# Second attention of a two-layer fusion model on eight cores: who copies the projected chunks, and how the query columns are cut

## The chip, the cores and the metric

One Trainium2 chip, all 8 cores. Each core runs the same program on its own share of the data, with no exchange between cores. The metric is the device time of the slowest core in microseconds. TensorE multiplies matrices into PSUM, VectorE and ScalarE work on PSUM and SBUF, POOL works on SBUF alone, SP issues DMAs.

## What is computed

The reference is a stack of five steps on 4 images of 56 x 56 tokens with 64 channels and 32 text tokens: a windowed attention, an attention with 4 heads, an expert layer, a second attention with 8 heads, and a last expert layer. The second attention is the part that matters here:

```python
def _L1_attn_ref(x, Wqkv, bqkv, W0, b0):
    b, n, d = x.shape                       # 4, 3168, 64
    h = Wqkv.shape[1] // (3 * d)            # 8 heads
    qkv = x @ Wqkv + bqkv
    q, k, v = jnp.reshape(qkv, (3, b, n, d, h))
    score = jnp.einsum('bnqh,btqh->bnth', q, k) * d ** (-0.5)
    attn = jax.nn.softmax(score, axis=1)
    av = jnp.einsum('bnnh,bnqh->bnqh', attn, v)
    out = av.reshape(b, n, d * h) @ W0 + b0
    return out
```

Only the diagonal of the attention is used, and the softmax runs over the queries: for each key the kernel needs the maximum and the sum of exponentials over all 3168 queries, and the score of the key with its own query. All else of the scores is thrown away.

## The kernel before

The program runs phases one after another: the windowed attention, the first attention, the first expert layer, then `phase_c` (the second attention's scores) and `phase_d` (the rest). The change touches the constants ahead of the phases, `phase_c`, and the list of rows in `shares` that `phase_c` gathers.

`phase_c` gathers 17 x 128 rows of x (L1588), turns them, and works through 8 heads, G = 0 to 7. For a head, TensorE projects 2 x 544 columns of queries and 544 of keys in 12 chunks of 136 columns, each three matmuls of fp32 (L1464, shown as six in the trace) into one PSUM bank; a chunk is copied to SBUF, `yq` or `yk`, with a scale (L1622). POOL then splits the copies into a main and a rest part, `stackk` and `stackq` (L1596 to L1601), and makes the product `prod` for the diagonal (L1604). For head 0 the copies and splits are made ahead of the loop, on ScalarE and VectorE.

The keys of a head lie in 13 row tiles of 128 (the last has 96). For a row tile the 3 x 1056 queries are cut into 8 parts of 3 x 132 = 396 columns (`KC`), two of which make a unit: two PSUM banks, four matmuls (two halves, two parts q that add up, L1484). For a unit VectorE takes the negated maximum over the 792 scores (L1574), ScalarE the exponential in place with a running sum (L1651, which leaves a second instruction that reads the accumulator). A tile has four units, u0 to u3.

The order is written out by hand in `ITEMS` and is the same on TensorE, VectorE and ScalarE, each of which works its queue in order. After u1 and after u3 of the first six tiles stands a chunk of the next head; the last head has none. After u1 of the last four tiles stands a "diagonal", some matmuls of one column (L1473) that VectorE copies out (L1582). Items take turns in four places of two PSUM banks each:

```python
r = place % RC * 2
place += 1
if r in held:
    await_read(*held[r])
held[r] = (G, (kind, n))
```

`await_read` (L1488) makes TensorE wait until the item four places before has been read: a unit by its exponential, a diagonal by VectorE's copy, a chunk by ScalarE's copy. Before the first chunk of a head ScalarE waits until POOL has made the product and the stacks of the head before (L1612 to L1616). At the start of a head TensorE waits for the stacks (L1528), and POOL waits for the last diagonal before the product (L1603).

Of the kernel before, what the change touches and what calls it, by code (L numbers as in the profile page):

```python
# [19 lines left out]
ALU = mybir.AluOpType  # L20
# [5 lines left out]
C = 64  # L26
# [354 lines left out]
QC = 3 * P  # L381
KC = 396
KU = 454
# [14 lines left out]
XT = 4 * NG // P  # L398
CH = 132
QCHUNKS = 2 * GI // CH  # L400
PJ = 136
NCHUNKS = 3 * NG // PJ
UT = QCHUNKS // 2
RC = 4
# [994 lines left out]
def phase_c(nc, io, x_tm, xqkv, nmx_all, es_all, diag_all, ident, ones, wv, b0, bg, bd3, iota8, later):  # L1399


    with ExitStack() as ctx:
# [42 lines left out]
        UH = RT * UT  # L1445
        off = lambda c: c // (QCHUNKS // 2) * NG + c % (QCHUNKS // 2) * CH

        with nc.Block() as block:
# [10 lines left out]
            def _(pe):  # L1459
# [17 lines left out]
                def unit(buf, n, r):  # L1477
                    t, u = divmod(n, UT)
                    w = P if t < RT - 1 else RLAST
                    for q in range(2):  # L1480
                        rows = stackq[:, buf, q, :].rearrange("p (j n) -> p j n", j=3)
                        for half in range(2):
                            c = 2 * u + half
                            last = pe.matmul(pb[0:w, r + half, 0:KC], stackk[:, buf, t * P:t * P + w], rows[:, :, off(c):off(c) + CH],  # L1484
                                             start=(q == 0), stop=(q == 1))
                    last.then_inc(s_full, 1)
# [60 lines left out]
            def _(dve):  # L1547

                for c in range(NCHUNKS):
                    dve.wait_ge(y_ready, c + 1)  # L1550
                    if c < QCHUNKS:
                        cols = slice(c * PJ, (c + 1) * PJ)
                        whole = yq[:, :, cols]
                        first, second = (stackq[:, 0, q, :].rearrange("p (j n) -> p j n", j=3)[:, :, cols] for q in range(2))
                        lanes = slice(0, P)
                    else:
                        cols = slice((c - QCHUNKS) * PJ, (c - QCHUNKS + 1) * PJ)
                        whole = yk[:, :, cols]
                        first = second = stackk[:, 0, :].rearrange("p (j n) -> p j n", j=3)[:, :, cols]
                        lanes = slice(C, P)  # L1560
                    dve.tensor_copy(first, whole).then_inc(first_ready, 1)
                    dve.wait_ge(first_ready, c + 1)
                    dve.tensor_tensor(second[lanes], whole[lanes], first[lanes].bitcast(F32), ALU.subtract).then_inc(first_stacked, 1)  # L1563
                place = 0
                for G in range(H1):
                    for kind, n in ITEMS:
# [4 lines left out]
                        if kind == "unit":  # L1571
                            w = P if n // UT < RT - 1 else RLAST
                            dve.wait_ge(s_full, G * UH + n + 1)
                            dve.tensor_reduce(nmx_all[0:w, G, n:n + 1], pb[0:w, r:r + 2, 0:KC],  # L1574
                                              AX.XY, ALU.max, negate=True).then_inc(max_done, 1)
                        elif kind == "diagonal":
# [33 lines left out]
            def _(act):  # L1610
                def chunk(G, c, bank):
                    if c == 0:  # L1612
                        wait(act, prod_ready, G)
                        wait(act, stacked, G - 1)
                        if G == 1:
                            act.wait_ge(first_stacked, NCHUNKS)  # L1616
                    act.wait_ge(pj_full, G * NCHUNKS + c + 1)
                    if c < QCHUNKS:
                        dst, scale = yq[:, :, c * PJ:(c + 1) * PJ], float(C ** -0.5)
                    else:  # L1620
                        dst, scale = yk[:, :, (c - QCHUNKS) * PJ:(c - QCHUNKS + 1) * PJ], 1.0
                    act.activation(dst, pb[:, bank, 0:3 * PJ].rearrange("p (j i) -> p j i", j=3), ACT.Copy, scale=scale).then_inc(y_ready, 1)  # L1622
# [18 lines left out]
                for G in range(H1):  # L1641
                    for kind, n in ITEMS:
                        if kind == "chunk" and G == H1 - 1:
                            continue
                        r = place % RC * 2
                        place += 1
                        if kind == "unit":
                            w = P if n // UT < RT - 1 else RLAST
                            act.wait_ge(max_done, G * UH + n + 1)
                            block_of = pb[0:w, r:r + 2, 0:KC]  # L1650
                            act.activation(block_of, block_of, ACT.Exp, bias=nmx_all[0:w, G, n:n + 1],  # L1651
                                           accum_out=es_all[0:w, G, n:n + 1]).then_inc(exp_done, 1)
                        elif kind == "chunk":
                            chunk(G + 1, n, r)

# [347 lines left out]
def shares():  # L2003
# [4 lines left out]
    for b in range(NB):  # L2008
        (qb, q0), (kb, k0), (vb, v0) = (begin(which, b) for which in range(3))
        for half in range(2):  # L2010
# [55 lines left out]
            wanted = []  # L2066
            for x, rows in ((qb, [q0 + i for i in mine]), (qb, [q0 + i for i in rest]),
                            (kb, [k0 + i for i in mine]), (vb, [v0 + i for i in mine])):
                rows = rows + rows[:NG - GI]
                wanted += [row_at[x, row] for row in rows]  # L2070
# [88 lines left out]
```

## Time and profile before

| What | Value |
|---|---|
| timed runs | median 1821.87 us of 3 (1815.01 to 1823.46) |
| profiled execution, span of the slowest core (core 5) | 1819.8 us |
| TensorE busy | 1618.1 us (89%) |
| VectorE busy | 1297.5 us (71%) |
| ScalarE busy | 1055.4 us (58%) |
| POOL busy | 428.8 us (24%) |
| stretch of the second attention's scores on core 5 | 1256 to 1712 us |

Times are microseconds from the span's start. A group of instructions is named by line, engine, operation and the tiles that it writes and reads. Busy time counts overlapping instructions once, so that it is less than their count by their mean. The idle time of an engine before a group is put down to the instruction that ended it. The granted clock is the share of TensorE's full 2.4 GHz that it was given.

### The profile page before, as it was taken

How to read it: one execution, taken by the hardware profiler on the slowest of the kernel's cores; microseconds unless marked ns; L12 is line 12 of the kernel's file. 1: busy time of each engine (PE TensorE's matmuls, PEld its weight loads, DVE VectorE, ACT ScalarE, POOL GpSimd, SP SyncE). 2: the span in 40 equal slices, each digit the busy share in tenths (PEclk: the TensorE clock that was granted, in tenths of full speed). 3: DMA queues.
4: the chain of work that ended last, by engine and by line, in shares of the span. 5: the costliest groups of instructions: out<-in, count | busy, mean ns of one | idle time of the engine just before them, and what ended most of it. 6: DMA issues, size and time to landing. Idle time of an engine off the chain costs nothing. (4 is left out here: it accounts for less than half of the span.)

```text
span 1819.8 us, 33869 instructions; the slowest of 8 cores (1779.1 to 1819.8 us)
## 1 busy us (share of the span) xinstructions
PE 1618.1 (89%) x10281; PEld 939.8 (52%) x10281; DVE 1297.5 (71%) x2317; ACT 1055.4 (58%) x2033; POOL 428.8 (24%) x344
## 2 busy tenths in 40 slices
PE   3888879996899999999999779937999999999968
PEld 3666656541233433333432545427788777887522
DVE  6999955466898899999880235415888888889834
ACT  3444444330466666666668323405999999999630
POOL 5666631112001000000000233151431343313111
PEclk9999975555699999999999877766999999999858
DMA  6000002787411100000000000010000000000000
GB/s 65 2 2 2 2 18 54 126 141 125 73 33 36 40 1 1 2 1 1 2 1 1 1 1 6 6 36 1 1 1 1 2 1 1 1 1 1 1 1 10
DMA packets 49310, 36.55 MB, mean 20 GB/s; under 512 B 32397, under 2 KB 44400, under 8 KB 49073
## 3 DMA queue, kind: packets, MB, share of 16 engines
q1 hardware_dynamic: 46466, 28.44, 9.1%
q0 software_dynamic: 2352, 5.93, 1.5%
q8 instruction: 93, 1.52, 0.3%
q14 instruction: 79, 0.65, 0.1%
q10 hardware_dynamic: 320, 0.00, 0.0%
HBM read 21.39 MB, written 12.98 MB: 19 GB/s over the span
## 5 line engine op out<-in xcount | busy, mean ns | idle before, releaser
L918 DVE TENSOR_REDUCE t_mx<-t_ps 128x1 f32<-128x454 f32 (+1 forms) x784 | 452.0, 623 | 68.6 <-PE t_ps L735 51.5
L1031 ACT ACTIVATE rows<-t_ps 128x768 f32<-128x768 f32 (+3 forms) x550 | 363.9, 711 | 153.3 <-PE t_ps L751 147.9
L1574 DVE TENSOR_REDUCE nmx_all<-c_ps 128x1 f32<-128x792 f32 (+1 forms) x416 | 382.9, 977 | 68.2 <-PE c_ps L1484 68.2
L1651 ACT ACTIVATE c_ps<-c_ps,nmx_all 128x792 f32<-128x792 f32 (+1 forms) x416 | 371.4, 904 | 37.2 <-DVE nmx_all L1574 32.9
L1484 PE MATMUL c_ps<-c_stackq,c_stackk 128*128 128x396 f32 (+1 forms) x1664 | 371.9, 361 | 7.5 <-DVE c_stackk L1563 5.1
L1484 PEld LDWEIGHTS c_ps<-c_stackq,c_stackk 128*128 128x128 f32 (+1 forms) x1664 | 277.2, 187 | 68.1 <-issue 60.2
L735 PE MATMUL t_ps<-Ks,Qs 96*128 96x454 bf16 (+1 forms) x784 | 283.3, 382 | 19.8 <-issue 9.3
L751 PE MATMUL t_ps<-Qs,Ks 99*128 99x384 bf16 (+3 forms) x1100 | 244.7, 305 | 8.0 <-ACT rows L1031 3.5
L763 PE MATMUL t_ps<-rows,V 128*17 128x384 f32 (+3 forms) x2200 | 207.5, 447 | 1.3 <-ACT rows L1031 1.3
L735 PEld LDWEIGHTS t_ps<-Ks,Qs 96*128 96x128 bf16 x784 | 70.9, 98 | 187.1 <-issue 170.7
L751 PEld LDWEIGHTS t_ps<-Qs,Ks 99*128 99x128 bf16 (+1 forms) x1100 | 95.7, 99 | 128.5 <-issue 78.1
L1376 POOL MEMSET f_rh<- 1x3584 f32 x1 | 3.1, 3076 | 429.4 <-POOLq L576 429.4
L1464 PE MATMUL c_ps<-xqkv,XH 65*128 65x136 f32 x576 | 95.9, 310 | 4.0 <-ACT xqkv L1630 4.0
L190 PE MATMUL a_p_vw<-a_w,a_vexp 128*128 128x128 f32 x588 | 78.6, 287 | 18.0 <-POOL a_vexp L316 18.0
L1464 PEld LDWEIGHTS c_ps<-xqkv,XH 65*128 65x128 f32 x576 | 81.5, 209 | 24.2 <-issue 23.6
L316 POOL TENSOR_TENSOR a_kexp<-a_kv,a_mask 128x896 f32<-128x896 f32 x42 | 71.8, 1709 | 75.8 <-DVE a_kv L261 75.6
L1651 ACT ACTIVATION_READ_ACCUMULATOR c_ps<-c_ps,nmx_all 128x1 f32 (+1 forms) x416 | 88.3, 212 | 0.0
L190 PEld LDWEIGHTS a_p_vw<-a_w,a_vexp 128*128 128x128 f32 x588 | 71.6, 198 | 28.4 <-issue 28.4
L763 PEld LDWEIGHTS t_ps<-rows,V 128*17 128x17 f32 (+1 forms) x2200 | 38.1, 95 | 78.3 <-issue 78.3
L316 POOL TENSOR_TENSOR a_vexp<-a_kv,a_mask 128x896 f32<-128x896 f32 x42 | 71.8, 1709 | 8.8 <-POOL a_kexp L316 8.5
L650 POOL DMA_INDIRECT G<-h_rows,row_of x28 | 27.0, 964 | 147.8 <-DMA h_rows<-rows 141.0
L278 DVE TENSOR_TENSOR a_prob<-a_prob,a_stat 128x256 f32<-128x256 f32 x42 | 56.9, 1355 | 4.6 <-DVE a_stat L277 0.5
(241 smaller groups left out, 1920.9 us busy)
## 6 DMA issues: line engine op xcount, KB each, us to landing
Ks<-k_parts SPq DMA_DIRECT2D x18, 396.0 KB, 13.4
h_rows<-rows SPq DMA_DIRECT2D x6, 768.0 KB, 4.9
XH<-in_x SPq DMA_DIRECT2D x3, 729.0 KB, 13.6
k_parts<-XH SPq DMA_DIRECT2D x3, 612.0 KB
k_parts<-XH SPq DMA_DIRECT2D x3, 576.0 KB
v_rows<-V SPq DMA_DIRECT2D x2, 850.0 KB, 20.7
Qs<-q_parts SPq DMA_DIRECT2D x18, 80.0 KB, 2.8
Qs<-q_parts SPq DMA_DIRECT2D x6, 208.0 KB, 7.5
```

The costliest lines, as they stand in the source:

```text
L190: last = pe.matmul(p_vw[:, w // 4, w % 4 * P:(w % 4 + 1) * P], vexp[:, g % 2, w, :, :].rearrange("p h k -> p (h k)"), w2[:].rearrange("p t ...
L278: dve.tensor_tensor(rows_of(g), rows_of(g), wide(2), ALU.mult).then_inc(p_ready, 1)
L316: pool.tensor_tensor(dst[:, g % 2], kv[:, g % 2, which, :].rearrange("p (w k) -> p w k", k=WT).unsqueeze(2).to_broadcast([P, HW, NH, WT]), ...
L735: pe.matmul(pb[:, bank, 0:k1 - k0], Qs[0:ROWS, h, t * P:(t + 1) * P], K[0:ROWS, h, k0:k1], start=True, stop=True).then_inc(mu_full, 1)
L751: last = pe.matmul(pb[0:m, h, 0:w], K[0:M0 + 3, h, s * P:s * P + m], Qs[0:M0 + 3, h, col:col + w], start=True, stop=True)
L763: last = pe.matmul(pb[32 * h:32 * h + D0 + 1, 4, 0:w], values[0:m, s, h, :], prob[0:m, s % 2, h, 0:w], start=(s == 0), stop=(s == NT - 1), ...
L918: dve.tensor_reduce(mx[:, t % 2, h, k:k + 1], pb[:, 5 + n % RING, 0:min(KU, N - k * KU)], AX.X, ALU.max, negate=True).then_inc(mu_free, 1)
L1031: act.activation(prob[0:m, s % 2, 2 * pair:2 * pair + 2, 0:w], pb[0:m, 2 * pair:2 * pair + 2, 0:w], ACT.Exp).then_inc(p_full, 1)
L1464: last = pe.matmul(pb[:, bank, part * PJ:(part + 1) * PJ], wh[:, G, part, :], xqkv[:, col:col + PJ], start=True, stop=True)
L1484: last = pe.matmul(pb[0:w, r + half, 0:KC], stackk[:, buf, t * P:t * P + w], rows[:, :, off(c):off(c) + CH], start=(q == 0), stop=(q == 1))
L1574: dve.tensor_reduce(nmx_all[0:w, G, n:n + 1], pb[0:w, r:r + 2, 0:KC], AX.XY, ALU.max, negate=True).then_inc(max_done, 1)
L1651: act.activation(block_of, block_of, ACT.Exp, bias=nmx_all[0:w, G, n:n + 1], accum_out=es_all[0:w, G, n:n + 1]).then_inc(exp_done, 1)
```

## The change

The copies of chunks for heads 1 to 7 move from ScalarE to VectorE, with their waits: VectorE makes them, at the same place in the order, as a multiplication by the scale. ScalarE keeps the chunks of head 0. The 1056 queries of a third are now cut into parts of 152, that is 6 of 152 and a last one of 144; a unit is two parts, so that u0, u1 and u2 have 2 x 456 = 912 columns and four matmuls, and u3 has one part with 432 columns, one bank and two matmuls. For this the queries stand without a gap in the gathered rows. The number of units, the order of the items and the four places stay.

```diff
--- before.py
+++ after.py
@@ -379,7 +379,6 @@
 G0 = 4
 D0 = C // G0
 QC = 3 * P
-KC = 396
 KU = 454
 NU = -(-N // KU)
 RING = 3
@@ -396,11 +395,12 @@
 RT = -(-3 * NG // P)
 RLAST = 3 * NG - (RT - 1) * P
 XT = 4 * NG // P
-CH = 132
-QCHUNKS = 2 * GI // CH
+CH = 152
 PJ = 136
+PROJECTED = 2 * NG // PJ
 NCHUNKS = 3 * NG // PJ
-UT = QCHUNKS // 2
+UT = 4
+KW = 3 * CH
 RC = 4
 DIAG = ((0, 4), (4, 7), (7, 10), (10, RT))
 
@@ -1443,7 +1443,8 @@
                 if u == 1 and t >= RT - len(DIAG):
                     ITEMS.append(("diagonal", t - RT + len(DIAG)))
         UH = RT * UT
-        off = lambda c: c // (QCHUNKS // 2) * NG + c % (QCHUNKS // 2) * CH
+        places = lambda u: [(at, min(CH, 2 * GI - at)) for at in range(2 * u * CH, min(2 * (u + 1) * CH, 2 * GI), CH)]
+        block_of = lambda w, r, u: pb[0:w, r:r + 2, 0:KW] if len(places(u)) == 2 else pb[0:w, r, 0:3 * places(u)[0][1]]
 
         with nc.Block() as block:
             @block.sync
@@ -1479,9 +1480,8 @@
                     w = P if t < RT - 1 else RLAST
                     for q in range(2):
                         rows = stackq[:, buf, q, :].rearrange("p (j n) -> p j n", j=3)
-                        for half in range(2):
-                            c = 2 * u + half
-                            last = pe.matmul(pb[0:w, r + half, 0:KC], stackk[:, buf, t * P:t * P + w], rows[:, :, off(c):off(c) + CH],
+                        for half, (at, n_q) in enumerate(places(u)):
+                            last = pe.matmul(pb[0:w, r + half, 0:3 * n_q], stackk[:, buf, t * P:t * P + w], rows[:, :, at:at + n_q],
                                              start=(q == 0), stop=(q == 1))
                     last.then_inc(s_full, 1)
 
@@ -1548,19 +1548,31 @@
 
                 for c in range(NCHUNKS):
                     dve.wait_ge(y_ready, c + 1)
-                    if c < QCHUNKS:
+                    if c < PROJECTED:
                         cols = slice(c * PJ, (c + 1) * PJ)
                         whole = yq[:, :, cols]
                         first, second = (stackq[:, 0, q, :].rearrange("p (j n) -> p j n", j=3)[:, :, cols] for q in range(2))
                         lanes = slice(0, P)
                     else:
-                        cols = slice((c - QCHUNKS) * PJ, (c - QCHUNKS + 1) * PJ)
+                        cols = slice((c - PROJECTED) * PJ, (c - PROJECTED + 1) * PJ)
                         whole = yk[:, :, cols]
                         first = second = stackk[:, 0, :].rearrange("p (j n) -> p j n", j=3)[:, :, cols]
                         lanes = slice(C, P)
                     dve.tensor_copy(first, whole).then_inc(first_ready, 1)
                     dve.wait_ge(first_ready, c + 1)
                     dve.tensor_tensor(second[lanes], whole[lanes], first[lanes].bitcast(F32), ALU.subtract).then_inc(first_stacked, 1)
+                def evacuate(G, c, bank):
+                    if c == 0:
+                        dve.wait_ge(prod_ready, G)
+                        wait(dve, stacked, G - 1)
+                    dve.wait_ge(pj_full, G * NCHUNKS + c + 1)
+                    if c < PROJECTED:
+                        dst, scale = yq[:, :, c * PJ:(c + 1) * PJ], float(C ** -0.5)
+                    else:
+                        dst, scale = yk[:, :, (c - PROJECTED) * PJ:(c - PROJECTED + 1) * PJ], 1.0
+                    dve.tensor_scalar(dst, pb[:, bank, 0:3 * PJ].rearrange("p (j i) -> p j i", j=3), scale, None, ALU.mult).then_inc(y_ready, 1)
+
+                dve.wait_ge(first_stacked, NCHUNKS)
                 place = 0
                 for G in range(H1):
                     for kind, n in ITEMS:
@@ -1571,8 +1583,11 @@
                         if kind == "unit":
                             w = P if n // UT < RT - 1 else RLAST
                             dve.wait_ge(s_full, G * UH + n + 1)
-                            dve.tensor_reduce(nmx_all[0:w, G, n:n + 1], pb[0:w, r:r + 2, 0:KC],
-                                              AX.XY, ALU.max, negate=True).then_inc(max_done, 1)
+                            scores = block_of(w, r, n % UT)
+                            dve.tensor_reduce(nmx_all[0:w, G, n:n + 1], scores, AX.XY if len(places(n % UT)) == 2 else AX.X,
+                                              ALU.max, negate=True).then_inc(max_done, 1)
+                        elif kind == "chunk":
+                            evacuate(G + 1, n, r)
                         elif kind == "diagonal":
                             t0, t1 = DIAG[n]
                             dve.wait_ge(dg_full, G * len(DIAG) + n + 1)
@@ -1609,16 +1624,11 @@
             @block.scalar
             def _(act):
                 def chunk(G, c, bank):
-                    if c == 0:
-                        wait(act, prod_ready, G)
-                        wait(act, stacked, G - 1)
-                        if G == 1:
-                            act.wait_ge(first_stacked, NCHUNKS)
-                    act.wait_ge(pj_full, G * NCHUNKS + c + 1)
-                    if c < QCHUNKS:
+                    act.wait_ge(pj_full, c + 1)
+                    if c < PROJECTED:
                         dst, scale = yq[:, :, c * PJ:(c + 1) * PJ], float(C ** -0.5)
                     else:
-                        dst, scale = yk[:, :, (c - QCHUNKS) * PJ:(c - QCHUNKS + 1) * PJ], 1.0
+                        dst, scale = yk[:, :, (c - PROJECTED) * PJ:(c - PROJECTED + 1) * PJ], 1.0
                     act.activation(dst, pb[:, bank, 0:3 * PJ].rearrange("p (j i) -> p j i", j=3), ACT.Copy, scale=scale).then_inc(y_ready, 1)
 
                 act.wait_ge(w_full, 1)
@@ -1647,11 +1657,9 @@
                         if kind == "unit":
                             w = P if n // UT < RT - 1 else RLAST
                             act.wait_ge(max_done, G * UH + n + 1)
-                            block_of = pb[0:w, r:r + 2, 0:KC]
-                            act.activation(block_of, block_of, ACT.Exp, bias=nmx_all[0:w, G, n:n + 1],
+                            scores = block_of(w, r, n % UT)
+                            act.activation(scores, scores, ACT.Exp, bias=nmx_all[0:w, G, n:n + 1],
                                            accum_out=es_all[0:w, G, n:n + 1]).then_inc(exp_done, 1)
-                        elif kind == "chunk":
-                            chunk(G + 1, n, r)
 
 
 def segments():
@@ -2064,9 +2072,8 @@
                     row_at.setdefault((x, row), len(flat))
                     flat.append(N + row if x == b else row)
             wanted = []
-            for x, rows in ((qb, [q0 + i for i in mine]), (qb, [q0 + i for i in rest]),
-                            (kb, [k0 + i for i in mine]), (vb, [v0 + i for i in mine])):
-                rows = rows + rows[:NG - GI]
+            for x, rows in ((qb, [q0 + i for i in mine + rest]), (kb, [k0 + i for i in mine]), (vb, [v0 + i for i in mine])):
+                rows = rows + rows[:len(rows) // GI * (NG - GI)]
                 wanted += [row_at[x, row] for row in rows]
             found.append({"batches": batches, "row_of": flat, "x_row_of": wanted,
                           "fourth": (s1, b).index(x_batch),
```

## Rows read from the trace of the kernel before

**Rows 1.** The page's head, and its busy time by engine (share, instructions).

```profile
span 1819.8 us, 33869 instructions; the slowest of 8 cores (1779.1 to 1819.8 us)
...
PE 1618.1 (89%) x10281; PEld 939.8 (52%) x10281; DVE 1297.5 (71%) x2317; ACT 1055.4 (58%) x2033; POOL 428.8 (24%) x344
```

**Rows 2.** Windows of 57 us, second attention: length, each engine's busy time, TensorE clock.

```profile
1313.00:1370.00 57.00, 56.81 (x307) 45.69 (x306) 48.12 (x57) 53.32 (x117) 18.88 (x5) 1.00 0.00 1
1655.00:1712.00 57.00, 54.50 (x262) 41.09 (x260) 52.97 (x65) 53.85 (x118) 3.66 (x1) 1.00 0.00 1
```

**Rows 3.** Page's costliest groups: busy, mean ns | idle before, releasers; two of them.

```profile
L1574 DVE TENSOR_REDUCE nmx_all<-c_ps 128x1 f32<-128x792 f32 (+1 forms) x416 | 382.9, 977 | 68.2 <-PE c_ps L1484 68.2
...
L1651 ACT ACTIVATE c_ps<-c_ps,nmx_all 128x792 f32<-128x792 f32 (+1 forms) x416 | 371.4, 904 | 37.2 <-DVE nmx_all L1574 32.9
```

**Rows 4.** Timeline, chunk tile: start, length in us, engine, line, operation, [idle <- releaser].

```profile
1339.45 0.20 ACT L1651 ACTIVATION_READ_ACCUMULATOR c_ps<-c_ps,nmx_all 128x1 f32 x1
1339.54 0.51 ACT L1622 ACTIVATE c_yk<-c_ps 128x408 f32<-128x408 f32 x1
...
1339.80 0.93 PE L1464 MATMUL c_ps<-xqkv,XH 65*128 65x136 f32 x6
1340.48 0.98 PE L1484 MATMUL c_ps<-c_stackq,c_stackk 128*128 128x396 f32 x4
...
1341.56 0.98 DVE L1574 TENSOR_REDUCE nmx_all<-c_ps 128x1 f32<-128x792 f32 x1 [0.61 <-PE c_ps L1484]
...
1342.64 0.90 ACT L1651 ACTIVATE c_ps<-c_ps,nmx_all 128x792 f32<-128x792 f32 x1 [0.19 <-DVE nmx_all L1574]
...
1343.55 0.89 ACT L1651 ACTIVATE c_ps<-c_ps,nmx_all 128x792 f32<-128x792 f32 x1
1344.35 0.20 ACT L1651 ACTIVATION_READ_ACCUMULATOR c_ps<-c_ps,nmx_all 128x1 f32 x1
```

**Rows 5.** Timeline, around a diagonal tile, same columns.

```profile
1309.65 0.20 ACT L1651 ACTIVATION_READ_ACCUMULATOR c_ps<-c_ps,nmx_all 128x1 f32 x1
...
1309.99 0.97 PE L1484 MATMUL c_ps<-c_stackq,c_stackk 128*128 128x396 f32 x4
...
1311.06 0.98 DVE L1574 TENSOR_REDUCE nmx_all<-c_ps 128x1 f32<-128x792 f32 x1 [0.47 <-PE c_ps L1484]
...
1312.14 0.90 ACT L1651 ACTIVATE c_ps<-c_ps,nmx_all 128x792 f32<-128x792 f32 x1 [0.49 <-DVE nmx_all L1574]
...
1313.05 0.89 ACT L1651 ACTIVATE c_ps<-c_ps,nmx_all 128x792 f32<-128x792 f32 x1
1313.85 0.20 ACT L1651 ACTIVATION_READ_ACCUMULATOR c_ps<-c_ps,nmx_all 128x1 f32 x1
...
1313.11 0.34 PE L1484 MATMUL c_ps<-c_stackq,c_stackk 128*96 128x396 f32 x1
```

**Rows 6.** Timeline, bare tiles, VectorE's maxima (14 merged) and three exponentials of ScalarE.

```profile
1346.46 12.55 DVE L1574 TENSOR_REDUCE nmx_all<-c_ps 128x1 f32<-128x792 f32 x14 [0.62 <-PE c_ps L1484]
...
1350.24 0.90 ACT L1651 ACTIVATE c_ps<-c_ps,nmx_all 128x792 f32<-128x792 f32 x1
...
1351.14 0.90 ACT L1651 ACTIVATE c_ps<-c_ps,nmx_all 128x792 f32<-128x792 f32 x1
...
1352.03 0.91 ACT L1651 ACTIVATE c_ps<-c_ps,nmx_all 128x792 f32<-128x792 f32 x1
```

**Rows 7.** Groups by line and form: maxima of two widths, exponentials of two widths.

```profile
L918 DVE TENSOR_REDUCE t_mx<-t_ps 128x1 f32<-128x454 f32 x672 | 396.0, 625 | 57.9 <-PE t_ps L735 44.1 <-remote 5.0 <-issue 2.3
L1574 DVE TENSOR_REDUCE nmx_all<-c_ps 128x1 f32<-128x792 f32 x384 | 354.1, 978 | 64.8 <-PE c_ps L1484 64.8
...
L1031 ACT ACTIVATE rows<-t_ps 128x768 f32<-128x768 f32 x288 | 218.6, 808 | 95.0 <-PE t_ps L751 94.7 <-issue 0.2
L1031 ACT ACTIVATE rows<-t_ps 128x512 f32<-128x512 f32 x240 | 130.9, 595 | 52.3 <-PE t_ps L751 47.3 <-remote 2.5
```

**Rows 8.** Groups by line and form, VectorE: one operand in PSUM, and SBUF alone.

```profile
L845 DVE TENSOR_TENSOR t_rest<-t_ps,XH 64x384 f32<-64x384 f32 x24 | 13.5, 561 | 40.8 <-ACT XH L969 40.8
...
L1561 DVE CAST c_stackq<-c_yq 128x408 fp32r<-128x408 f32 x8 | 3.5, 442 | 37.7 <-ACT c_yq L1622 37.7
```

**Rows 9.** Timeline at a head's start: POOL's product, the first chunk's matmuls.

```profile
1314.30 3.67 POOL L1604 TENSOR_TENSOR c_prod<-c_yq,c_yk 64x1632 f32<-64x1632 f32 x1 [8.44 <-PE c_ps L1473]
...
1317.51 0.88 PE L1464 MATMUL c_ps<-xqkv,XH 65*128 65x136 f32 x6
```

**Rows 10.** Windows of 20 us at the start, TensorE: length, busy, granted clock.

```profile
60.00:80.00 20.00, 16.78 (x225) 1.00 0.00 1
```

## Prediction

> **What bounds the kernel now.** I began with the page's head and its busy line [rows 1]: the span of the slowest core is 1819.8 us, against a median of 1821.87 us for the timed runs. I take the profiled execution as the median run and add my sum to 1821.87. TensorE is marked busy for 89% of the span, but ends of matmuls are modelled, so that share settles nothing. The diff touches the second attention alone, so I next cut its stretch, 1256 to 1712 us, into equal windows [rows 2]: ScalarE is busy 53.3 of 57 us and VectorE 48.1 (the first of the two rows). ScalarE looks like the bound. The grouped lines warn against it [rows 3]: ScalarE still idles 37.2 us before its exponentials, 32.9 of them waiting for VectorE's maxima, and VectorE idles 68.2 us before those maxima, all of it waiting for score matmuls. Three engines that wait for each other in a circle are held by a loop, not by one engine's work. So I read the timeline of single row tiles.
>
> The loop comes from the ring of four PSUM places: TensorE starts item k only when item k-4 has been read. A row tile is one of three kinds. Per head, tiles 0 to 5 hold u0 u1 c u2 u3 c (c is a projected chunk, not in the last head): 6 x 7 = 42 tiles. Tiles 9 to 12 hold u0 u1 d u2 u3 (d is a diagonal): 4 x 8 = 32. The other 8 x 13 - 74 = 30 are four bare units.
>
> *Chunk tile* [rows 4]. The exponential of u1 ends with its accumulator read at 1339.45 + 0.20 = 1339.65. Four places on is the tile's second chunk: its first matmul starts at 1339.80 (0.15 later). The first matmul of the next tile's u0 starts at 1340.48 (0.68 later), and u0's four matmuls end after 0.98. VectorE's maximum starts 0.10 later at 1341.56 and takes 0.98; the exponential starts 0.10 later at 1342.64; that of u1 starts 0.91 later at 1343.55 and its read ends 1.00 after that, at 1344.55. The sum is 0.15 + 0.68 + 0.98 + 0.10 + 0.98 + 0.10 + 0.91 + 1.00 = 4.90 us, and the loop closes: this u1 frees the place of the same chunk one tile on. The copy of a chunk by ScalarE (the row at 1339.54) is not a term of it.
>
> *Diagonal tile* [rows 5]. The read of a u3 ends at 1309.85, the next tile's u2 may start (its place is four items on): matmuls from 1309.99 (0.14) for 0.97, then 0.10, the maximum 0.98, 0.10, the exponential of u2 at 1312.14, that of u3 0.91 later, and 1.00 to the end of its read at 1314.05. The sum is 4.20 us, again the measured distance. The same loop runs from u1 over the next u0 to the next u1.
>
> *Bare tile* [rows 6]. Exponentials follow each other every 0.895 us and maxima every 0.89 (12.55 us for 14, less the last one's overlap), so ScalarE's own work is the bound: 4 x 0.895 = 3.58 us. The loop of one place, from the pieces above, is 0.14 + 0.97 + 0.10 + 0.98 + 0.10 + 1.00 = 3.29, which leaves 0.29 of slack.
>
> As a test of the count: 42 x 4.90 + 32 x 4.20 + 30 x 3.58 = 448 us, of a stretch of 456 us that holds a start as well [rows 2].
>
> **The change part by part.**
>
> *Widths.* The 1056 query columns (times 3) of a tile were four units of 792; they become three of 912 (2 x 456) and one, u3, of 432. Total elements and the number of maxima and exponentials (416) stay, so the sum of work of VectorE and ScalarE stays. The length of one step of a loop does not. For 120 more elements:
> - Maximum: 978 ns at 792 and 625 at 454 [rows 7] give 353/338 = 1.04 ns an element, so +0.125 us. u3: 360 fewer, -0.375.
> - Exponential: the exponentials of the first attention take 808 ns at 768 and 595 at 512 [rows 7], 0.83 ns an element, so +0.10 us (u3: -0.30). In proportion to 0.90 us at 792 it would be 0.136; I take 0.10, since a fixed part shows, and keep 0.136 as the upper end.
> - Matmuls: the granted clock in this stretch is 1.00, 2.4 GHz [rows 2], so 60 more columns are 25 ns and four matmuls +0.10 us. By the nearest rows [rows 4] the ends are 0.09 and 0.13: a chunk's six matmuls of 136 columns start within 0.68, 0.114 each, the score matmuls of 396 take (0.98 - 0.34)/3 = 0.213 each with the last one's own 0.34 [rows 5] left out, which is 0.38 ns a column; in proportion to 0.213 it is 32 ns each.
>
> *Chunk tile, after.* Walk the same loop for u1: accumulator read of u1, chunk, u0 of the next tile, u1. Both units on it are wide. Its terms grow by 0.10 (matmuls of u0), 0.125 (its maximum), and 0.10 + 0.10 (two exponentials): +0.425, so 5.33 us. The other loop (u3, chunk, u2, u3) holds one wide and the short unit: 4.90 + 0.10 + 0.125 + 0.10 - 0.30 = 4.93. All engines work in order, so the longer loop sets both. The short unit gives nothing back, since it isn't on the long loop. 42 x 0.425 = +17.9 us.
>
> *Diagonal tile, after.* The loop u1, next u0, next u1 grows by the same four terms to 4.63; u3, u2, u3 becomes 4.20 + 0.325 - 0.30 = 4.23. 32 x 0.425 = +13.6 us.
>
> *Bare tile, after.* The work of ScalarE stays 3.58, the loop of one place with a wide unit becomes 3.29 + 0.325 = 3.615. +0.035 x 30 = +1.1 us.
>
> *Removed from ScalarE:* 84 chunk copies of about 0.5 us (0.51 in rows 4), 42 us of work. ScalarE waits for maxima there already, and the copies are in no loop, so I count 0.
>
> *Added to VectorE:* 84 scaled copies of 408 fp32 elements out of PSUM. No such row exists before. From above, a subtraction of 384 fp32 elements with one operand in PSUM is 561 ns [rows 8], with 24 elements more 586; from below a copy of 408 from SBUF is 442 [rows 8]. I take the first, which reads PSUM, some 0.50 of it not overlapped with the next (0.978 against 0.89 for maxima). VectorE's work in a chunk tile is then 4 x 0.89 + 2 x 0.50 = 4.56, under 5.33. What hides it: counted from the chunk's first matmul, its last ends at 0.93 [rows 4], the copy at 0.93 + 0.10 + 0.59 = 1.62, while u0's matmuls end at 0.68 + 1.08 = 1.76 and its maximum may start at 1.86. So 0.24 of cover, and what the copy takes over 0.83 would enter the loop. Behind the copy on VectorE wait the maxima of the next units, then ScalarE. The longest loop over VectorE's queue (u2's exponential, next u1's matmuls, maxima of u1, copy, maximum and exponential of u2) is 0.14 + 1.07 + 0.10 + 1.015 + 0.50 + 1.105 + 0.10 + 1.10 = 5.13, also below 5.33. Cost 0.
>
> *The moved wait.* The first chunk of a head now makes VectorE wait for POOL's product and stacking. POOL's product starts at 1314.30 and takes 3.67, to 1317.97 [rows 9]; the first chunk's matmuls run from 1317.51 for 0.88, to 1318.39 [rows 9], so the data come later than the product; wider units move the chunk further back. Cost 0; were 0.5 us to show in each of 7 heads it would be 3.5 us. The stacking ends before the product, on the same queue. No DMA is moved; POOL's own work is the same.
>
> *Removed matmuls:* two of 16 per tile, 208 in all. TensorE's queue waits for places, so this saves nothing on a loop beyond what the terms above hold.
>
> Sum: 17.9 + 13.6 + 1.1 = +32.6 us, **1854.5 us**. With the ends of the terms (matmuls 0.09 to 0.13, each exponential 0.10 to 0.136) a tile on the long loop grows by 0.415 to 0.527, 31 to 39 us on 74 tiles, with 0 to 2.5 us for bare tiles and up to 3.5 for the wait: 1852.6 to 1867.
>
> **The rivals.**
>
> *ScalarE is the bound and its relief is seen (faster).* If the ring's loop didn't hold the chunk tiles, they would fall to the work of the fullest engine, 4.56 us of VectorE: -0.34 x 42 = -14 us, 1807.6. For it: ScalarE busy 53.3 of 57 [rows 2]. Against: the loop adds up to the measured 4.90 without the copy, and ScalarE waits for VectorE in each tile (0.19 in rows 4). It decides where a chunk's matmuls begin without waiting for the exponential four items before. The Trainium skill (Perfetto Trace Analysis, Identifying the Most-Contended Engine) would take occupancy as the sign of the bottleneck of these engines and have that engine optimized first; by that rule ScalarE is the right one to relieve. The rows speak against the rule here, since the waits form a circle. 9%.
>
> *The two loops trade.* If the short unit let alternate rounds run ahead, a tile of the first two kinds would grow by the mean of the two loops only: (0.425 + 0.03)/2 = 0.23, 74 x 0.23 + 1 = +18 us, 1840. Against: in-order queues. 10%.
>
> *VectorE becomes the bound in chunk tiles.* If a copy occupied 0.9 us in place of 0.50, the loop over VectorE's queue is 5.53, 0.2 over mine: +8.4 us, 1863. Twice my cost (1.0) gives 5.63, +12.6, 1867. Against: the PSUM rows [rows 8]. 8%.
>
> *TensorE's clock falls*, since TensorE idles more. At 1.2 GHz the 0.98 and 0.68 of a loop would about double, some +1 us on 74 tiles, 1930. Against: early in the run TensorE is busy 16.8 of 20 us at a granted 1.00 [rows 10]. 3%.
>
> **How the numbers follow.** The forecast, 1854.5, gets 70%. Lower ends: 1840 (10%), 1807.6 (9%); upper ends: 1863 to 1867 (8%), 1930 (3%). A range of 1836 to 1871 leaves out the faster case and the clock, 12%, and some of the tails. About 0.5%, 9 us, is what a measurement of this kernel can tell from no change. Faster by more comes from the first rival alone, 0.06; within it, that rival half true, 0.03; slower, all the other cases, 0.91.
>
> **What would show it.** Right: distance of equal exponentials 5.3 us in chunk tiles, 4.6 in diagonal tiles, 3.6 in bare ones; ScalarE's idle time for VectorE grows from 33 us to about 100 (42 x 1.75 + 32 x 1.05, the loop less 3.58); VectorE idles before u0's maximum, waiting for matmuls; chunk copies about 0.59 us. Wrong: chunk tiles at or under 4.9, or maxima that start directly behind a copy; a granted clock under 1.00 in this stretch; any growth outside of it.

## The result and the profile after

The changed kernel takes 1853.45 us (median of 4 runs, 1844.72 to 1858.39), the kernel before 1819.89 us (median of 4, 1815.01 to 1823.46): a ratio of 1.0177, 95% interval 1.0154 to 1.0200. The forecast was 1854.5, +32.6 us; the medians differ by 33.6 and the two profiled spans by 1851.5 - 1819.8 = 31.7. The slowest core of this profile is core 1.

The page of the changed kernel: head, busy time by engine, and the two groups that answer to [rows 3] (busy, mean ns | idle before, releaser):

```profile
span 1851.5 us, 33453 instructions; the slowest of 8 cores (1808.7 to 1851.5 us)
...
PE 1613.4 (87%) x10073; PEld 918.0 (50%) x10073; DVE 1341.9 (72%) x2401; ACT 1025.5 (55%) x1949; POOL 428.9 (23%) x344
...
L1661 ACT ACTIVATE c_ps<-c_ps,nmx_all 128x912 f32<-128x912 f32 (+3 forms) x416 | 371.1, 892 | 99.2 <-DVE nmx_all L1587 98.1
L1587 DVE TENSOR_REDUCE nmx_all<-c_ps 128x1 f32<-128x912 f32 (+3 forms) x416 | 385.2, 976 | 40.4 <-PE c_ps L1484 40.3
```

Against [rows 1, 3]: ScalarE lost 84 copies and its busy time fell from 1055.4 to 1025.5 us, yet its idle time before exponentials rose from 37.2 to 99.2 us, 98.1 of it waiting for maxima. VectorE got the copies, and its busy time rose from 1297.5 to 1341.9. The work moved as the change says; the time went into waits.

The copies on VectorE, from the groups by line and form, and one window of the second attention (length, busy TensorE, weight loads, VectorE, ScalarE, POOL, granted clock), which answers to [rows 2]:

```profile
L1573 DVE TENSOR_SCALAR c_yq<-c_ps 128x408 f32<-128x408 f32 x56 | 32.4, 578 | 10.3 <-PE c_ps L1465 10.3
```

```profile
1313.00:1370.00 57.00, 51.64 (x261) 39.37 (x260) 50.87 (x65) 45.29 (x97) 18.93 (x5) 1.00 0.00 1
```

A copy takes 578 ns. No engine came nearer to being full than ScalarE was: TensorE's marked time fell from 56.8 to 51.6 us of 57, ScalarE from 53.3 to 45.3, VectorE rose from 48.1 to 50.9. The granted clock is 1.00, as before.

The timeline of a chunk tile, the loop of [rows 4]:

```profile
1340.76 0.19 ACT L1661 ACTIVATION_READ_ACCUMULATOR c_ps<-c_ps,nmx_all 128x1 f32 x1
...
1341.10 0.93 PE L1465 MATMUL c_ps<-xqkv,XH 65*128 65x136 f32 x6 [0.39 <-ACT c_ps L1661]
1341.78 1.07 PE L1484 MATMUL c_ps<-c_stackq,c_stackk 128*128 128x456 f32 x4
...
1342.14 0.58 DVE L1573 TENSOR_SCALAR c_yq<-c_ps 128x408 f32<-128x408 f32 x1 [0.37 <-PE c_ps L1465]
1342.96 1.11 DVE L1587 TENSOR_REDUCE nmx_all<-c_ps 128x1 f32<-128x912 f32 x1 [0.23 <-PE c_ps L1484]
...
1344.16 1.00 ACT L1661 ACTIVATE c_ps<-c_ps,nmx_all 128x912 f32<-128x912 f32 x1 [1.10 <-DVE nmx_all L1587]
...
1345.18 1.00 ACT L1661 ACTIVATE c_ps<-c_ps,nmx_all 128x912 f32<-128x912 f32 x1
1346.10 0.19 ACT L1661 ACTIVATION_READ_ACCUMULATOR c_ps<-c_ps,nmx_all 128x1 f32 x1
```

From the end of one u1's accumulator read (1340.76 + 0.19 = 1340.95) to the next (1346.29) are 5.34 us. Between them stand the chunk's matmuls 0.15 later, u0's matmuls 0.68 later and 1.07 long (0.98 before), u0's maximum 1.11 (0.98), its exponential to u1's 1.02 (0.91), u1's exponential to the end of its read 1.11 (1.00). These four terms carry the whole growth of 0.44. VectorE's copy starts at 1342.14 and ends 0.23 us before u0's maximum starts: VectorE is idle there, waiting for TensorE. ScalarE idles 1.10 us before u0's exponential.

The timeline around a diagonal tile, the loop of [rows 5] taken from u1 to u1:

```profile
1372.35 0.21 ACT L1661 ACTIVATION_READ_ACCUMULATOR c_ps<-c_ps,nmx_all 128x1 f32 x1
...
1372.70 1.07 PE L1484 MATMUL c_ps<-c_stackq,c_stackk 128*128 128x456 f32 x4 [0.36 <-ACT c_ps L1661]
...
1373.88 1.11 DVE L1587 TENSOR_REDUCE nmx_all<-c_ps 128x1 f32<-128x912 f32 x1 [0.23 <-PE c_ps L1484]
...
1375.08 1.00 ACT L1661 ACTIVATE c_ps<-c_ps,nmx_all 128x912 f32<-128x912 f32 x1
...
1376.10 1.00 ACT L1661 ACTIVATE c_ps<-c_ps,nmx_all 128x912 f32<-128x912 f32 x1
1377.02 0.19 ACT L1661 ACTIVATION_READ_ACCUMULATOR c_ps<-c_ps,nmx_all 128x1 f32 x1
```

From 1372.56 to 1377.21: 4.65 us, with the same four terms grown. In all, read off the first exponentials of tiles in the timeline: chunk tiles 5.35 us (4.90 before), diagonal tiles 4.63 (4.20; the first of the four 4.71, 4.45 before), bare tiles 3.64 (3.58). 42 x 0.45 + 24 x 0.43 + 8 x 0.26 + 30 x 0.06 = 33 us.

All of the growth lies in this stretch. From the start of the first exponential to the end of the last it took 452.3 us before (1259.48 to 1711.81) and takes 483.8 us now (1259.72 to 1743.51), 31.5 us more; behind it the rest of the program takes 108.0 us in both profiles.

### The profile page after: what moved, and what is told of

Same layout as the page of the kernel before. It is cut to its first block and busy times, and to the rows that moved or that the text cites. A ratio compares the mean times of both kernels' runs of the same rounds, so it can differ in the third digit from the quotient of the medians.

```text
span 1851.5 us, 33453 instructions; the slowest of 8 cores (1808.7 to 1851.5 us)
## 1 busy us (share of the span) xinstructions
PE 1613.4 (87%) x10073; PEld 918.0 (50%) x10073; DVE 1341.9 (72%) x2401; ACT 1025.5 (55%) x1949; POOL 428.9 (23%) x344
## 5 line engine op out<-in xcount | busy, mean ns | idle before, releaser
L918 DVE TENSOR_REDUCE t_mx<-t_ps 128x1 f32<-128x454 f32 (+1 forms) x784 | 452.0, 623 | 68.0 <-PE t_ps L735 51.6
L1661 ACT ACTIVATE c_ps<-c_ps,nmx_all 128x912 f32<-128x912 f32 (+3 forms) x416 | 371.1, 892 | 99.2 <-DVE nmx_all L1587 98.1
L1587 DVE TENSOR_REDUCE nmx_all<-c_ps 128x1 f32<-128x912 f32 (+3 forms) x416 | 385.2, 976 | 40.4 <-PE c_ps L1484 40.3
L1484 PE MATMUL c_ps<-c_stackq,c_stackk 128*128 128x456 f32 (+2 forms) x1456 | 368.7, 386 | 31.2 <-ACT c_ps L1661 22.4
L1484 PEld LDWEIGHTS c_ps<-c_stackq,c_stackk 128*128 128x128 f32 (+1 forms) x1456 | 247.6, 187 | 110.7 <-issue 88.0
L1661 ACT ACTIVATION_READ_ACCUMULATOR c_ps<-c_ps,nmx_all 128x1 f32 (+1 forms) x416 | 81.1, 195 | 0.0
L1611 POOL CAST c_stackk<-c_yk 128x1632 fp32r<-128x1632 f32 x7 | 10.8, 1546 | 219.6 <-PE c_ps L1484 188.6
```

The source lines that it names most:

```text
L918: dve.tensor_reduce(mx[:, t % 2, h, k:k + 1], pb[:, 5 + n % RING, 0:min(KU, N - k * KU)], AX.X, ALU.max, negate=True).then_inc(mu_free, 1)
L1484: last = pe.matmul(pb[0:w, r + half, 0:3 * n_q], stackk[:, buf, t * P:t * P + w], rows[:, :, at:at + n_q], start=(q == 0), stop=(q == 1))
L1587: dve.tensor_reduce(nmx_all[0:w, G, n:n + 1], scores, AX.XY if len(places(n % UT)) == 2 else AX.X, ALU.max, negate=True).then_inc(max_done, 1)
L1661: act.activation(scores, scores, ACT.Exp, bias=nmx_all[0:w, G, n:n + 1], accum_out=es_all[0:w, G, n:n + 1]).then_inc(exp_done, 1)
```

## The experiments

The theory: each kind of tile has a period that is the length of a loop through the ring of four places, and the three wide units, not the copies, made the loops longer. Rivals: the copies on VectorE make the loss; a wide unit costs wherever it stands; the tiles are held by the work of an engine. Every kernel below starts from the changed one. A tile's period is the distance between the first exponentials of two neighbouring tiles.

### The copies alone

```diff
-CH = 152
+CH = 132
```

Four units of 2 x 396 again; VectorE still copies.

> The changed kernel with the widths of before: VectorE makes the copies, all four units have 2 x 396 columns. Loop theory: the copies are in no loop, so chunk tiles stay at 4.90 us, diagonal tiles at 4.20, bare tiles at 3.58, and the time is that of the kernel before within 0.3% (ratio 0.997 to 1.003); ScalarE loses 42 us of copies and gains as much idle time. Rival, VectorE's copies make the loss: most of the 1.8% shows here, ratio 1.012 to 1.018. Rival, ScalarE is the bound: faster, chunk tiles near 4.6, ratio about 0.993.

Measured: ratio 1.0004 (0.9978 to 1.0029). Groups of this run, then two neighbouring chunk tiles' first exponentials (start, length):

```profile
L1587 DVE TENSOR_REDUCE nmx_all<-c_ps 128x1 f32<-128x792 f32 (+1 forms) x416 | 383.0, 976 | 26.6 <-PE c_ps L1484 19.3 <-issue 0.4
L1661 ACT ACTIVATE c_ps<-c_ps,nmx_all 128x792 f32<-128x792 f32 (+1 forms) x416 | 371.5, 901 | 70.2 <-DVE nmx_all L1587 69.5 <-issue 0.4
```

```profile
1383.88 0.90 ACT L1661 ACTIVATE c_ps<-c_ps,nmx_all 128x792 f32<-128x792 f32 x1 [0.58 <-DVE nmx_all L1587]
...
1388.78 0.90 ACT L1661 ACTIVATE c_ps<-c_ps,nmx_all 128x792 f32<-128x792 f32 x1 [0.57 <-DVE nmx_all L1587]
```

The tile stays at 4.90 us, and the stretch from the first exponential to the last takes 452.7 us, against 452.3. ScalarE's idle time before exponentials rises from 37.2 us [rows 3] to 70.2: of 42 us of copies taken away, most became waiting. VectorE's idle time before maxima falls from 68.2 us [rows 3] to 26.6: the copies stand in time in which it had waited. So the copies cost nothing on VectorE and their removal gains nothing on ScalarE. Both rivals that put the price or the gain on the copies fall.

### The widths alone

```diff
-                        elif kind == "chunk":
-                            evacuate(G + 1, n, r)          # VectorE
...
+                        elif kind == "chunk":
+                            chunk(G + 1, n, r)             # ScalarE, with its waits as before
```

The first two lines go from VectorE's queue, the last two come into ScalarE's; the two comments are not in the code.

> The changed kernel with the copies back on ScalarE, at their old place in its queue: only the widths (912, 912, 912, 432) are new. Loop theory: the whole loss shows here, chunk tiles 5.34 us, diagonal tiles 4.63, bare tiles 3.64, ratio 1.017 to 1.019. Rival, VectorE's copies make the loss: ratio 1.000 to 1.005.

Measured: ratio 1.0138 (1.0101 to 1.0174). First exponentials of two neighbouring chunk tiles:

```profile
1392.17 1.00 ACT L1652 ACTIVATE c_ps<-c_ps,nmx_all 128x912 f32<-128x912 f32 x1 [0.81 <-DVE nmx_all L1575]
...
1397.52 1.00 ACT L1652 ACTIVATE c_ps<-c_ps,nmx_all 128x912 f32<-128x912 f32 x1 [0.82 <-DVE nmx_all L1575]
```

The period is 5.35 us, that of the whole change; diagonal and bare tiles are at 4.63 and 3.64 too. The ratio came out under the 1.017 to 1.019 that I wrote down. The missing part does not lie in the second attention: its stretch from the first exponential to the last takes 484.0 us here, 483.8 with the whole change and 452.3 before, so the widths carry all of it. What differs is the rest of the program: behind the last exponential this profile has 102.7 us, those of the two kernels 108.0, and that of the run with the copies alone 103.8.

### Narrow unit first

```diff
-CH = 152
+PARTS_OF = (112, 152, 112, 152)
-        places = lambda u: [...]
+        places = lambda u: [(2 * sum(PARTS_OF[:u]) + half * PARTS_OF[u], PARTS_OF[u]) for half in range(2)]
...
```

> The changed kernel with widths 672, 912, 672, 912 (parts of 112 and 152 queries): as many matmuls as before (16 a tile), widest unit as wide as in the change. Loop theory: the first unit of a pair stands on the loop with its matmuls, its maximum and its exponential, the second with its exponential alone, so a loop changes by -0.10 - 0.125 - 0.10 + 0.10 = -0.225 us: chunk tiles 4.68, diagonal tiles 3.98, bare tiles 3.64 (+0.06): -0.225 x 74 + 0.06 x 30 = -15 us, ratio about 0.992. Rival, wide units cost by themselves wherever they stand: two units of 912 in place of three give two thirds of the loss, ratio about 1.012.

Measured: ratio 1.0046 (1.0022 to 1.0069), slower by a little where I had expected a gain. Chunk tiles take 4.94 us in place of 4.68 (the first of a head does take 4.67), diagonal tiles 4.43 in place of 3.98; bare tiles 3.64 as expected, but for the first of them, 3.8 to 4.0. The timeline of a chunk tile shows which loop I had left out:

```profile
1339.33 0.19 ACT L1660 ACTIVATION_READ_ACCUMULATOR c_ps<-c_ps,nmx_all 128x1 f32 x1
...
1339.66 0.93 PE L1464 MATMUL c_ps<-xqkv,XH 65*128 65x136 f32 x6 [0.19 <-ACT c_ps L1660]
1340.34 0.87 PE L1483 MATMUL c_ps<-c_stackq,c_stackk 128*128 128x336 f32 x4
...
1341.05 0.99 PE L1483 MATMUL c_ps<-c_stackq,c_stackk 128*128 128x456 f32 x4
...
1342.15 1.11 DVE L1586 TENSOR_REDUCE nmx_all<-c_ps 128x1 f32<-128x912 f32 x1
...
1343.35 1.00 ACT L1660 ACTIVATE c_ps<-c_ps,nmx_all 128x912 f32<-128x912 f32 x1 [0.17 <-DVE nmx_all L1586]
1344.27 0.19 ACT L1660 ACTIVATION_READ_ACCUMULATOR c_ps<-c_ps,nmx_all 128x1 f32 x1
```

From the end of a wide u1's read (1339.52): the chunk (0.14), the narrow u0's matmuls (0.68), the wide u1's matmuls 0.71 after these and 0.99 long, its own maximum (0.11 and 1.11), its own exponential with the read (0.09 and 1.11), to 1344.46. That is 4.94 us, and the loop runs from u1 through TensorE's queue to the next u1, past u0's maximum and exponential altogether. In the kernel before it was shorter than the loop through u0, so it did not show. In a diagonal tile there is a third loop as well:

```profile
1369.03 1.00 ACT L1660 ACTIVATE c_ps<-c_ps,nmx_all 128x912 f32<-128x912 f32 x1 [0.35 <-DVE nmx_all L1586]
...
1370.04 0.78 ACT L1660 ACTIVATE c_ps<-c_ps,nmx_all 128x672 f32<-128x672 f32 x1
1370.74 0.20 ACT L1660 ACTIVATION_READ_ACCUMULATOR c_ps<-c_ps,nmx_all 128x1 f32 x1
...
1371.08 1.06 PE L1483 MATMUL c_ps<-c_stackq,c_stackk 128*128 128x456 f32 x4
...
1372.25 1.11 DVE L1586 TENSOR_REDUCE nmx_all<-c_ps 128x1 f32<-128x912 f32 x1
...
1373.45 1.00 ACT L1660 ACTIVATE c_ps<-c_ps,nmx_all 128x912 f32<-128x912 f32 x1 [0.34 <-DVE nmx_all L1586]
```

The narrow u0 is read at 1370.94; its place goes to u3 of the same tile, whose matmuls start 0.14 later, whose maximum starts at 1372.25, whose exponential starts at 1373.45; the next u0 follows. From u3's exponential to the next one are 1373.45 - 1369.03 = 4.42 us. The pair here is u3 and the next u0, wide first.

### Wide unit first

The mirror: `PARTS_OF = (152, 112, 152, 112)`.

> The mirror of the run above: widths 912, 672, 912, 672, the same instructions in number and size, in another order. Loop theory: +0.225 us on the loops, chunk tiles 5.13, diagonal tiles 4.43, bare tiles 3.64: +18 us, ratio about 1.010. Rival, wide units cost wherever they stand: the same time as its mirror.

Measured: ratio 1.0090 (1.0059 to 1.0122). First exponentials of two chunk tiles and of two diagonal tiles:

```profile
1389.50 0.99 ACT L1660 ACTIVATE c_ps<-c_ps,nmx_all 128x912 f32<-128x912 f32 x1 [0.60 <-DVE nmx_all L1586]
...
1394.64 0.99 ACT L1660 ACTIVATE c_ps<-c_ps,nmx_all 128x912 f32<-128x912 f32 x1 [0.61 <-DVE nmx_all L1586]
...
1430.16 0.99 ACT L1660 ACTIVATE c_ps<-c_ps,nmx_all 128x912 f32<-128x912 f32 x1
...
1434.60 0.98 ACT L1660 ACTIVATE c_ps<-c_ps,nmx_all 96x912 f32<-96x912 f32 x1
```

Periods 5.14 and 4.44, as the loops of the prediction have them. The same instructions in another order differ from the run above by 0.20 us in a chunk tile and by nothing in most diagonal tiles, where another loop holds either order at 4.43 (the first of the four takes 4.70 here and 4.44 above). The intervals of the two ratios overlap at their ends; the stretch from the first exponential to the last, 470.8 us here and 461.8 above, tells them apart. So a wide unit does not cost the same wherever it stands, and yet none of these orders gains.

### Wide, narrow, narrow, wide

`PARTS_OF = (152, 112, 112, 152)`, to see the third loop by itself.

> The changed kernel with widths 912, 672, 672, 912. It tells whether a third loop in diagonal tiles, u0, u3 of the same tile, next u0 (0.14 + matmuls of u3 + 0.10 + its maximum + 0.10 + its exponential + that of u0), is what held the narrow-first run at 4.43 there. With the third loop: u3 and u0 both wide, diagonal tiles 4.63. With the two loops of the prediction alone: 4.43 (u1, u0, u1: one wide, one narrow). Chunk tiles 5.13 by either; ratio 1.013 or 1.010.

Measured: ratio 1.0120 (1.0065 to 1.0176). Two chunk tiles, two diagonal tiles:

```profile
1394.93 0.99 ACT L1660 ACTIVATE c_ps<-c_ps,nmx_all 128x912 f32<-128x912 f32 x1 [0.42 <-DVE nmx_all L1586]
...
1400.09 1.00 ACT L1660 ACTIVATE c_ps<-c_ps,nmx_all 128x912 f32<-128x912 f32 x1 [0.42 <-DVE nmx_all L1586]
...
1431.21 0.99 ACT L1660 ACTIVATE c_ps<-c_ps,nmx_all 128x912 f32<-128x912 f32 x1
...
1435.86 0.99 ACT L1660 ACTIVATE c_ps<-c_ps,nmx_all 128x912 f32<-128x912 f32 x1
```

Diagonal tiles take 4.65 us, which only the loop with two wide neighbours u3 and u0 gives. The third loop is there. Chunk tiles are at 5.16, 0.03 over the sum.

### Two chunks in one place

```diff
+CH = 132
-                if u % 2 == 1 and t * 2 + u // 2 < NCHUNKS:
-                    ITEMS.append(("chunk", t * 2 + u // 2))
+                if u == 1 and 2 * t < NCHUNKS:
+                    ITEMS.append(("chunk", t))
...
-                            chunk(G + 1, n, r)
+                            for half in range(2):
+                                chunk(G + 1, 2 * n + half, r + half)
```

VectorE copies both, and TensorE waits for both before it takes the place again.

> Four equal units of 792 again, VectorE copies; the two chunks of a tile now follow u1 together and share one place (one bank each), so a chunk tile holds five items in place of six. Loop theory: the loop u1, chunk, u0, u1 of 4.90 us is gone; what is left is u1, u0, u1 (4.20) and the way from the end of u2's exponential over both chunks' matmuls to the next u2's exponential, 0.15 + 1.37 + 0.98 + 0.10 + 0.98 + 0.10 + 1.00 = 4.68, so chunk tiles near 4.68, the others unchanged: -9 us, ratio 0.993 to 0.997. Rival, chunk tiles are held by engines' own work (VectorE 4.56, TensorE about 4.6, both no less than now): chunk tiles stay at 4.90, ratio 1.000.

Measured: ratio 0.9947 (0.9919 to 0.9975), median 1813.32 us. The loop in its timeline:

```profile
1397.75 0.19 ACT L1663 ACTIVATION_READ_ACCUMULATOR c_ps<-c_ps,nmx_all 128x1 f32 x1
...
1398.09 1.63 PE L1465 MATMUL c_ps<-xqkv,XH 65*128 65x136 f32 x12 [0.16 <-ACT c_ps L1663]
1399.47 0.98 PE L1484 MATMUL c_ps<-c_stackq,c_stackk 128*128 128x396 f32 x4
...
1400.55 0.98 DVE L1588 TENSOR_REDUCE nmx_all<-c_ps 128x1 f32<-128x792 f32 x1
...
1401.63 0.90 ACT L1663 ACTIVATE c_ps<-c_ps,nmx_all 128x792 f32<-128x792 f32 x1 [0.97 <-DVE nmx_all L1588]
1402.44 0.19 ACT L1663 ACTIVATION_READ_ACCUMULATOR c_ps<-c_ps,nmx_all 128x1 f32 x1
```

From the end of u2's read (1397.94): twelve chunk matmuls from 1398.09, u2's from 1399.47, its maximum at 1400.55, its exponential at 1401.63, the end of its read at 1402.63: 4.69 us, against 4.68 in the sum. The same matmuls, maxima, copies and exponentials as in the run with the copies alone, and 0.2 us less a tile, for one place less taken. The tiles were held by the ring. The edit also moves a tile's second chunk from behind u3 to behind u1; no run here separates that from the place saved, but the loop with one place less was worked out ahead and gives the measured period.

### Who copies, with the loop opened

The run above with the copies on ScalarE.

> Chunks in pairs in one place, four units of 792, as in the pair run before, but ScalarE makes the copies as in the kernel before. It tells whether the copies' move pays once the loop of 4.90 us is opened. Loop theory: the way that sets 4.70 (end of u2's exponential, both chunks' matmuls, next u2) holds no copy, so the tile stays near 4.70 and the ratio near 0.995; ScalarE's work there is 4 x 0.895 + 2 x 0.50 = 4.58, close below. Rival, with the loop shorter ScalarE becomes the bound and the move pays: chunk tiles 4.8 to 5.0, ratio 0.998 to 1.002.

Measured: ratio 0.9945 (0.9909 to 0.9982), chunk tiles 4.70 us. It makes no difference here either which engine copies.

### A diagonal that takes no place

```diff
-                if u == 1 and t >= RT - len(DIAG):
-                    ITEMS.append(("diagonal", t - RT + len(DIAG)))
+        DIAG_AT = {(RT - len(DIAG) + d) * UT + UT - 1 - d: d for d in range(len(DIAG))}
...
                         if kind == "unit":
+                            if n in DIAG_AT:
+                                diagonal(G, DIAG_AT[n], r)      # columns 504 and on of the unit's bank
                             unit(G % 2, n, r)
```

With `CH = 132`; VectorE copies the diagonal out ahead of that unit's maximum.

> Four equal units of 792, VectorE copies; a diagonal takes no place: its matmuls write spare columns of the bank of a unit (u3, u2, u1, u0 in the four last tiles in turn) just ahead of that unit's, and VectorE copies it out ahead of that unit's maximum. Same matmuls and copies, one item fewer in four tiles of a head. Loop theory: the 4.20 us of a diagonal tile came from the fifth item; without it the tile falls to 3.6 to 3.9 us (the place's loop 3.29 once lengthened by 0.85, TensorE's own work 3.6 to 3.9): -10 to -19 us, ratio 0.990 to 0.995. Rival, the diagonal costs by its matmuls (0.7 us on TensorE): 4.20 stays, ratio 1.000.

Measured: ratio 0.9982 (0.9953 to 1.0011), no difference that can be told. The four tiles take about 4.5, 4.0, 4.4 and 3.6 us, together 16.6 against 17.1 before. TensorE and ScalarE around two of the diagonals:

```profile
1427.16 0.83 PE L1474 MATMUL c_ps<-ones,c_prod 64*128 64x1 f32 x6
...
1427.92 2.44 PE L1484 MATMUL c_ps<-c_stackq,c_stackk 128*128 128x396 f32 x12
...
1429.64 0.21 ACT L1660 ACTIVATION_READ_ACCUMULATOR c_ps<-c_ps,nmx_all 128x1 f32 x1
1430.15 0.90 ACT L1660 ACTIVATE c_ps<-c_ps,nmx_all 128x792 f32<-128x792 f32 x1 [0.31 <-DVE nmx_all L1593]
1430.29 0.77 PE L1474 MATMUL c_ps<-ones,c_prod 64*128 64x1 f32 x6
...
1433.27 0.89 ACT L1660 ACTIVATE c_ps<-c_ps,nmx_all 96x792 f32<-96x792 f32 x1 [0.30 <-DVE nmx_all L1593]
```

The diagonals now stand three units apart, in u3, u2, u1 and u0 of the four tiles. The read of the unit four places before the last diagonal ends at 1429.85, so its place is free; the diagonal's matmuls start at 1430.29, 0.44 us later, where an item that only waits for its place starts about 0.14 later. TensorE was still at the three units ahead of it. From diagonal to diagonal TensorE takes 1430.29 - 1427.16 = 3.13 us for a diagonal and three units, and ScalarE's exponentials behind the diagonals are as far apart, 1433.27 - 1430.15 = 3.12, where three exponentials take 2.69. So here the ring no longer holds the tiles but TensorE's own work, the rival that I had written down: it costs some 0.43 us at each of the last three diagonals. At the first one of a head the step from one exponential to the next is 1.82 us (1422.06 to 1423.88), 0.92 over the 0.895 and near the 0.85 of a whole diagonal, which I had spread over four rounds. There the diagonal's matmuls start 0.25 us behind the read of the unit four places before, so the ring still holds.

### Both edits together

> Both edits of the two runs above together. Loop theory: the gains lie in different tiles and add up, -19 to -28 us, ratio 0.985 to 0.990. Rival, engines' own work: ratio near 1.000.

Measured: ratio 0.9934 (0.9905 to 0.9962), median 1811.79 us, chunk tiles 4.70. Nearly all of it is the gain of the chunk pairs; the diagonal's part again lies within the intervals. This and the two runs with chunk pairs are faster than both kernels.

## Why the prediction was right, and where it was not

- *What bounds it.* Right, and shown: with the copies moved from ScalarE to VectorE at the old widths, the time is the same (1.0004), and with one item less in the ring of a chunk tile, and the same work, it falls (0.9947). The Trainium skill (Perfetto Trace Analysis, Identifying the Most-Contended Engine) would have the engine of highest occupancy optimized first. ScalarE, at 53.3 of 57 us, was that engine among those for which it takes occupancy, and relieving it by 42 us gave nothing: here the measurement decides against the rule, as the waits ran in a circle. The same page (the Trainium skill, Perfetto Trace Analysis, Optimization Strategy) says that a gap which repeats on the engine that should be saturated can mean too little SBUF or PSUM for the next tile, by the count of buffers or the size of tiles. With that the runs agree: one place less taken per tile closed 0.2 us of gap.
- *The widths.* Right in mechanism and nearly in size. Per loop I had 0.10 + 0.125 + 0.10 + 0.10 = 0.425; the timeline shows 0.09 + 0.13 + 0.11 + 0.11. Chunk tiles 5.35 against 5.33, diagonal tiles 4.63 against 4.63. The widths alone carry the loss. One kind of tile was not seen: the first diagonal tile of a head took 4.45 us before where the count has 4.20, and it grew by 0.26 in place of 0.425, 1.3 us less over 8 heads. Chunk tiles grew by about 1 us more in all than the sum says and bare tiles by 0.75 more, so that 33 stands against 32.6 partly by luck, as these misses cancel.
- *Bare tiles.* The term was small and mis-sized: +0.06 us a tile where I had +0.035, 0.75 us in all.
- *The copies on VectorE.* Right: 578 ns against an estimate of 586, and 0.23 us of cover against 0.24. ScalarE's wait for maxima came to 98 us against about 100; the terms written down for it, 42 x 1.75 + 32 x 1.05, give 107.
- *The moved wait for POOL's product.* Costed at nothing. The run with the copies alone contains it, and its ratio of 1.0004 leaves no room for more than its interval; its stretch of exponentials is 0.4 us longer than before.
- *The rivals.* ScalarE's relief gave nothing. The two loops did not trade: chunk tiles sit at the longer loop. VectorE did not become the bound. The granted clock is 1.00 in the windows of this stretch from 1313 us on; in the first, 1256 to 1313, it is 0.94, against 0.95 before, as both kernels enter the stretch at 0.50, the lower level of 1.2 GHz (1250 to 1256 us, TensorE busy 1.6 of the 6 us before and 1.5 after).
- *What the working missed.* The list of loops was not complete. "The loop u1, next u0, next u1" and its twin were the longest in the changed kernel, so the number held; the loop from u3 to the next u0 in diagonal tiles and the one from u1 through TensorE's queue to the next u1 in chunk tiles were not on the list. They did no harm to this forecast, and they made the expectation of the narrow-first run miss its sign. The expectation for the diagonal missed because it counted TensorE's own work by whole tiles, 3.6 to 3.9 us, while the diagonals stand three units apart, and because it took a mean over rounds of the ring for the first of them.

What stays open: why a chunk tile of the wide, narrow, narrow, wide order is 0.03 us longer than its sum, and why the rest of the program behind the scores takes between 101 and 108 us from profile to profile.

## What to carry to other kernels

Where several engines hand blocks round a ring of buffers, write down every loop from a buffer's release back to itself, with the in-order queues as edges, and compare the longest with the measured period before any busy share is believed; busy shares of 93% and 84% did not make ScalarE or VectorE the bound here. In such a ring a wider block costs its growth on every engine of the loop, and in none of the orders tried here did the narrow blocks pay for the wide ones. Fewer items in the ring helped where the ring was the bound, in the chunk tiles; at the diagonals it helped little, as an engine's own work lay close behind the loop. So set each engine's own work beside the loops, over the stretch in which the items really repeat.
